# Loads issued after the first layer with outermost dimensions of 4 and 7, and the expert weights' low part made later

## The edit

The last four loads no longer wait for the filter's transform (`p_wf`) but for the first layer's four groups of matmuls (`p_l1`), and come in the order `W2`, `WM`, `EWF`, `E2`. Their source has an outermost dimension of 4, or of 7 for the 98 rows of `EWF`, instead of 128 or 98. The load of `ones` stands ahead of the wait. The copy into `EW1` stands later on ScalarE, where a second copy of row 96 stood, and that second copy is gone; VectorE makes the low part of rows 64 to 96 (not 97), after the third norm of the first sequence.

```diff
@@ sync_program
-            sp.wait_ge(p_wf, 4)
-            sp.dma_start(EWF[0:98, :], ew1).then_inc(l_ew, 16)
-            sp.dma_start(W2[:, :], w2).then_inc(l_w2, 16)
-            sp.dma_start(WM[:, :], wm).then_inc(l_wm, 16)
-            sp.dma_start(E2[:, :], e2).then_inc(l_e2, 16)
             sp.dma_start(TS[96:98, :], ones).then_inc(l_one, 16)
+            sp.wait_ge(p_l1, 4)
+            slow = lambda a: a.rearrange("(a p) n -> a p n", a=4)
+            sp.dma_start(W2[:, :], slow(w2)).then_inc(l_w2, 16)
+            sp.dma_start(WM[:, :], slow(wm)).then_inc(l_wm, 16)
+            sp.dma_start(EWF[0:98, :], ew1.rearrange("(a p) n -> a p n", a=7)).then_inc(l_ew, 16)
+            sp.dma_start(E2[:, :], slow(e2)).then_inc(l_e2, 16)
@@ tensor_program, up
-                    pe.wait_ge(a_ew, 2)
+                    pe.wait_ge(v_ewl, 1)
@@ vector_program
             normed(0, 0, half(Y0, 0), half(XN, 0))
-            ve.wait_ge(a_ew, 1)
-            ve.scalar_tensor_tensor(out=EW1[64:98, :], in0=EWF[64:98, :], scalar=SC, in1=EW1[64:98, :],
-                                    op0=ALU.mult, op1=ALU.subtract).then_inc(v_ewl, 1)
             gated(1)
...
             third_norm(0)
+            ve.wait_ge(a_ew, 1)
+            ve.scalar_tensor_tensor(out=EW1[64:97, :], in0=EWF[64:97, :], scalar=SC, in1=EW1[64:97, :],
+                                    op0=ALU.mult, op1=ALU.subtract).then_inc(v_ewl, 1)
             heads(0)
@@ scalar_program
-            ac.wait_ge(l_ew, 16)
-            ac.activation(EW1[0:98, :], EWF[0:98, :], ACT.Copy, scale=SC).then_inc(a_ew, 1)
...
             turned2(1)
-            ac.wait_ge(v_ewl, 1)
-            ac.activation(EW1[96:97, :], EWF[96:97, :], ACT.Copy, scale=SC).then_inc(a_ew, 1)
+            ac.wait_ge(l_ew, 16)
+            ac.activation(EW1[0:98, :], EWF[0:98, :], ACT.Copy, scale=SC).then_inc(a_ew, 1)
             hidden2(1, 0)
```

## The program it belongs to

```python
def _ffn(x, ...):                        # layer norm, linear, silu, linear, + x
    y = jax.nn.silu(_layernorm(x) @ W1 + b1)
    return y @ W2 + b2 + x

# xattn
fz = rfft(layernorm(z @ W_in + b_in), n=2 * L)
wfh = rfft(window[:, None] * h, n=2 * L)
y = _ffn(x, W1a, W1b) * irfft(wfh * fz)[:, idx]
y = _ffn(y, W2a, W2b)
# experts
t = (x @ Wm + bm).reshape(bs * L_ * H, HD)
w = softmax(t @ expert_emb);  topw, topi = top_k(w, 2)
hmid = gelu(einsum('td,edi->tei', t, W1) + b1)
eo = einsum('tei,eio->teo', hmid, W2) + b2
out = (take_along_axis(eo, topi) * topw).sum(1).reshape(bs, L_, d) @ Wo + bo
# both parts: x = x + tanh(g) * part(layernorm(x))
```

## The kernel as it stood

| | before |
|---|---|
| time, median of 3 runs (us) | 170.17 (170.0 to 170.55) |
| the profiled execution's own time | 170.26 |
| its span, slowest core (spans of all cores) | 168.4 (152.7 to 168.4) |
| busy share PE / DVE / ACT / POOL | 93% / 59% / 56% / 29% |
| DMA | 16.52 MB, mean 98 GB/s |
| chain that ended last | PE 76%, DVE 13%, ACT 4%, POOL 3% |

### Profiler output for the unedited kernel

How to read it: one execution, slowest core, us unless ns; L and a number is a source line. 1 busy time by engine, 2 the same in 40 slices (tenths; PEclk the granted TensorE clock), 3 DMA queues, 4 the chain that set the end, 5 groups by cost and what they waited for, 6 DMA issues and landing times.

```text
span 168.4 us, 2400 instructions; the slowest of 8 cores (152.7 to 168.4 us)
## 1 busy us (share of the span) xinstructions
PE 157.2 (93%) x860; PEld 76.3 (45%) x860; DVE 99.2 (59%) x206; ACT 95.0 (56%) x120; POOL 49.6 (29%) x46
## 2 busy tenths in 40 slices
PE   6999999999999999849999999868899999999993
PEld 1379584588888888711175121111122233221252
DVE  4029969972747061699524989999733323333262
ACT  3723686340023723899996756334478866788820
POOL 2001300031101031004004074656681544544540
PEclk9999999888888888875578888888888888888888
DMA  3999303970000000000019979431069942740001
GB/s 71 222 320 302 127 0 117 276 280 2 0 0 4 2 0 0 0 0 0 0 33 207 192 194 154 108 92 57 31 124 230 239 129 66 123 158 0 0 4 62
DMA packets 6546, 16.52 MB, mean 98 GB/s; under 512 B 1505, under 2 KB 2913, under 8 KB 6306
## 3 DMA queue, kind: packets, MB, share of 16 engines
q1 hardware_dynamic: 6534, 16.37, 37.5%
HBM read 15.58 MB, written 0.79 MB: 97 GB/s over the span
## 4 chain that ended last, share of the span: by engine, by line
PE 76%; DVE 13%; ACT 4%; POOL 3%; issue 2%; DVEq 0%; POOLq 0%
PE PS L336 17%; PE PS L352 13%; PE PS L581 5%; PE PS L391 5%; PE PS L570 5%; PE PS L401 4%; PE PS L507 3%; POOL W L1198 3%; PE PS L593 3%; PE PS L425 3%; PE PS L487 2%; DVE XA L828 2%; PE PS L371 2%; PE PS L597 2%; DVE TS L733 2%
## 5 line engine op out<-in xcount | busy, mean ns | idle before, releaser
L1028 ACT ACTIVATE SPEC<-PS 128x1024 f32<-128x1024 f32 x40 | 38.6, 1029 | 12.1 <-PE PS L336 10.8
L336 PE MATMUL PS<-TS,EW 98*128 98x512 f16 x124 | 41.1, 466 | 2.9 <-DVE TS L733 2.5
L336 PEld LDWEIGHTS PS<-TS,EW 98*128 98x128 f16 x124 | 10.3, 105 | 41.5 <-ACT SPEC L1028 18.5
L1198 POOL TENSOR_TENSOR W<-W,XA 128x512 f32<-128x512 f32 x18 | 22.9, 1273 | 20.9 <-DVE XA L828 20.0
L352 PE MATMUL PS<-SPEC,E 128*32 128x512 f32 x152 | 23.1, 706 | 2.4 <-DVE XA L828 2.4
L1153 POOL TENSOR_TENSOR SM<-SM 128x2 f32<-128x2 f32 (+1 forms) x6 | 5.3, 876 | 48.8 <-DVE SM L666 33.2
L1198 POOL TENSOR_TENSOR W<-W,XT 128x512 f32<-128x512 f32 x10 | 12.7, 1274 | 13.2 <-DVE XT L828 12.8
L828 DVE SCALAR_TENSOR_TENSOR XA<-PS,CV,HW 128x512 f32<-128x512 f32 x10 | 7.5, 747 | 7.9 <-PE PS L352 7.6
L828 DVE SCALAR_TENSOR_TENSOR XA<-PS,CV,S 128x512 f32<-128x512 f32 x9 | 6.6, 748 | 8.1 <-PE PS L352 8.0
L352 PEld LDWEIGHTS PS<-SPEC,E 128*32 128x32 f32 x152 | 3.6, 114 | 12.4 <-DVE XA L828 6.2
L1042 ACT ACTIVATE XT<-PS,CV 128x256 f32<-128x256 f32 x4 | 2.0, 565 | 12.5 <-PE PS L371 12.5
(11 more groups left out here) (176 smaller groups left out, 260.1 us busy)
## 6 DMA issues: line engine op xcount, KB each, us to landing
S<-wtd SPq DMA_DIRECT2D x32, 128.0 KB, 3.8
HW<-wtd SPq DMA_DIRECT2D x32, 128.0 KB, 4.3
W<-in_w SPq DMA_DIRECT2D x2, 512.0 KB, 8.5
W<-in_w SPq DMA_DIRECT2D x1, 1024.0 KB, 10.9
EWF<-in_ew SPq DMA_DIRECT2D x1, 784.0 KB
E<-in_e SPq DMA_DIRECT2D x1, 640.0 KB, 12.2
CW<-in_cw SPq DMA_DIRECT2D x1, 512.0 KB, 5.6
X<-in_x SPq DMA_DIRECT2D x1, 512.0 KB, 8.4
```

The costliest lines, as they stand in the source:

```text
L336: m = pe.matmul(pre(k)[:, 512 * q:512 * q + 512], w, TS5[0:98, b, 2 * p + q, :, :].rearrange("p g n -> p (g n)"), start=True, stop=True)
L1028: ac.activation(HB[n % NH][p][:, :], pre(k), ACT.Gelu, scale=1.0 / (SC * SC)).then_inc(a_gelu, 1)
L1198: po.tensor_tensor(AC[b][:, :], AC[b][:, :], PR[n % 3][:, :], ALU.add).then_inc(g_ac, 1)
```

## A guess before measuring

The prediction took cores 2 and 3, at clock 0.81 and 168.4 us, to set the end; at full clock, 154.4 plus about 1.9 plus 0 to 1 us gives 156 to 157.5. It predicted 157 us, range 155 to 170.6.

## Measured

The edit saved 8.0% of the run time.

| | before | after |
|---|---|---|
| time, median (us) | 170.19 (170.0 to 170.55, 4 runs) | 156.88 (155.92 to 157.12, 4 runs) |
| the profiled execution's own time | 170.26 | 156.89 |
| its spans, fastest to slowest core | 152.7 to 168.4 | 152.7 to 155.1 |
| busy share PE / DVE / ACT / POOL | 93% / 59% / 56% / 29% | 90% / 63% / 60% / 34% |

The ratio is 0.9205, with a 95% interval of 0.9164 to 0.9246. Cores that had the full clock before need the same time as before: the fastest takes 152.7 us in both profiles. What went away is the group of cores that needed 168.

The account below looks back on a forecast made before the run.

Parts of the forecast that it names:

- The lower clock of one pair of cores sets the end: Cores 2 and 3 need 168.4 us, neighbours 154.4, with the same instructions; core 2's clock is 0.81 from 30 us.
- What a full clock is worth: Whole run: cores 2 and 3 join the others, 154.4 plus about 1.9 plus 0 to 1 us, giving 156 to 157.5.
- The change spreads the burst: Last loads: four DMA engines at an estimated 22 GB/s each carry 1 MB from 31.8 to about 45 us.
- An undisturbed core may lose up to 1 us: Cores at full clock: they ask for the expert weights at about 50 us, costing up to 1 us.
- the way to 172 us: Second layer: weights land after 48.59 us and stall TensorE, clock still 0.81, about 172 us; slower overall 0.18.
- The clock falls while the matmuls run, VectorE is full and the loads come in: First layer, core 2: clock falls from 1.00 to 0.81 as 2.7 MB come in at 328 to 385 GB/s.
- the forecast's way to an unchanged 170 us: First layer: if fp32 matmuls alone make the clock fall, nothing moves and time stays 170 us; same 0.26.
- The copies of the expert weights cost nothing at their new places: ScalarE's copy replaces a 1.91 us row copy; VectorE's 2.29 us low part fits 4.38 us idle before the heads.
- core 1 took the same burst at full clock: First layer, core 1: the reason given why joining the others was likeliest, "though not by much"; faster 0.56.

## Afterwards

### Why the prediction was right, and which step of it missed

The prediction was 157 us with a range of 155 to 170.6 us, faster at 0.56; measured were 156.88 us. Point by point:

- *The lower clock of one pair of cores sets the end.* Right for the profiled execution, and the lower clock is the main cause of the outcome. A pair is two neighbouring cores, 0 and 1, 2 and 3, and so on. In 26 further executions of the kernel before, 99 of 104 pairs had the lower clock, so more had to be cured than the one pair. In the kernel before, the 2.7 MB of last loads come in beside the first layer's matmuls, the granted TensorE clock of at least one pair of cores falls from 1.00 to 0.81 there, and it never comes back to 1.00. With nothing put back but the old wait of those loads, the changed kernel took 170.25 us; the kernel before with nothing changed but this wait took 156.15 to 156.88 us in three executions of four (the fourth 174.58).
- *What a full clock is worth.* Right: the disturbed cores were forecast to join the others at 154.4 us and the kernel to end 1.9 us later, at 156 to 157.5 us. The slowest core needed 155.1 us, and its execution 156.89 us.
- *The change spreads the burst, because four DMA engines carry the loads, 1 MB in 12 us.* This step failed. The load of the second-layer weights (1 MB) took 7.3 us on core 2, and 7.1 us with plain sources, that is without the outermost dimensions of 4 and 7. The core still moved up to 385 GB/s, with a mean share of 1.00 over all 16 DMA engines. The change moves the burst out of the first layer; the dimensions spread nothing, and with plain sources the kernel took 156.79 us. That the time came out at 157 us all the same is luck in this step: the move alone sufficed.
- *An undisturbed core may lose up to 1 us, because it asks for the expert weights at 50 us.* No loss shows: the cores at full clock needed 152.7 to 154.6 us before and 152.7 to 155.1 us after. On core 2 all late loads had landed by 46 us, and the expert weights were asked for at 51.48 us. The loss was derived from the slow load that did not exist, and so was the way to 172 us, a stall of the second layer: its weights landed at about 39.5 us (32.17 plus 7.3) and were read at 46.10 us.
- *The clock falls while the matmuls run, VectorE is full and the loads come in.* VectorE has no part in it that shows: with its ten operations on the spectra replaced by two short sums and the loads early, it was busy for 1.08 of the 4 us in question, and the kernel took 170.42 us. Nor do the matmuls do it by themselves, which was the forecast's way to an unchanged 170 us: with the same matmuls and no loads beside them, 11 of 12 executions (of three kernels with late loads) took 155.92 to 157.12 us.
- *The copies of the expert weights cost nothing at their new places.* Right. They bring nothing either: with the old copies and only the late wait, ScalarE idled 4.96 us for the load and that execution still took 156.88 us.
- *That "core 1 took the same burst at full clock" makes it uncertain.* Core 1 did take the same loads at 1.00, though at 170 GB/s between 25 and 32 us, where core 2 had 310. The rate of one core decides nothing: core 0 had 324 GB/s and stayed at 1.00, and core 3 had 158 GB/s and fell. What was wrong is what was made of it. Whether a pair falls varies from one execution to the next, with a share that depends on the loads. In the kernel before 99 of 104 pairs fell, and none of 26 executions went without one. So a core at full clock in one profile says little about how likely the fall is.

Open is why the same burst does no harm 9 us later, beside TensorE work that is also without a gap: 512-column matmuls in the first layer, 128 and 256 columns and many more weight loads behind it. The loads came at a lower mean rate there, 257 GB/s on core 2 between 36 and 44 us against 352 between 28 and 32 us before. That alone does not explain it: with the old wait in the changed kernel, core 2 had 282 GB/s between 28 and 32 us and 259 in the 4 us behind them, and its clock fell at 33 us. Nor is a full TensorE with a burst enough everywhere: between 14 and 16 us core 2 of the kernel before took 311 GB/s beside 256-column matmuls, with TensorE busy for 2.00 and VectorE for 1.94 of the 2 us, at 1.00. No run tells whether it is the kind of matmul or how long the engines had been busy.

### What to carry to other kernels

Where a kernel runs on all cores, look at the span and the granted clock of each core before anything else: two groups of cores with the same instructions and different clocks are a difference that no wait explains, here of 154 and 168 us. Then find the window in which the clock falls, and move what can be moved out of it. Loads that are needed only some 20 us later are the first candidates; one wait gave 8%. Try it in several executions, because a weaker burst may look like a cure in one of them: loads paced at 77 GB/s gave 156 us twice and 170 us three times. And a change that only makes the fall rarer does not show in the time of the slowest core: with 1 MB of the loads beside the first layer 13 of 24 pairs fell, and all 6 executions took 170 us. And read the rate of a transfer in the trace before believing that a reshaped access pattern slows it.

### What the runs showed of the hardware

- A third level of the TensorE clock, 0.81 of full speed, lies between 0.50 and 1.00. On core 2 of the kernel before, it was entered at 29.6 us while the engine was busy without a gap. It was left only for a stretch at 0.50 from about 73 to 87 us, behind a pause of TensorE from about 70 to 72 us, after which 0.81 came back and not 1.00. It held to the end of the span at 168.3 us, though the loads had ended by 35 us.
- It is entered by pairs of neighbouring cores: in no recorded execution had one core of a pair a mean clock under 0.9 and the other not. Different pairs were hit from one execution to the next. The Trainium skill's page "TensorE: Matmul & The Clock Gate", in its "Part 1: The HAM clock gate", describes a peak-current limiter that takes "the whole die" to 13/16 once a third core of it starts dense matmuls, and holds it while the load lasts. The level agrees (13/16 is 0.8125, and the rows show 0.81), and so does its holding, to the end of the span. The rest does not: here single pairs fell while the other pair of the same die stayed at 1.00. And with all four cores of each die in the same matmuls, but the loads moved away from the first layer, 46 of 48 pairs kept a mean clock of 0.93 or more. The measurement decides for this kernel: what tips a pair over is the loads beside the first layer's matmuls, 99 of 104 pairs with them.
- A source with an outermost dimension of 4 moved 1 MB in 7.3 us, against 7.1 us with the plain one.
